# Three more slots for turned pixels in the buffer of arriving x, wv kept where x was split, and other orders from the column units to the row units

**Trace summary.** The page is one execution under the profiler, slowest core; times in us unless marked ns, Lnnn a source line. Parts: engine busy times, 40 slices in busy tenths (PEclk is TensorE's granted clock), DMA queues, the critical chain, the costliest instruction groups (busy, mean ns, idle before and its releaser), DMA issues.

```text
span 475.9 us, 12651 instructions; the slowest of 8 cores (467.4 to 475.9 us)
## 1 busy us (share of the span) xinstructions
PE 450.8 (95%) x4896; PEld 424.8 (89%) x4896; DVE 361.6 (76%) x851; ACT 235.6 (50%) x701; POOL 196.9 (41%) x199
## 2 busy tenths in 40 slices
PE   4897999999999787899999999999999999999997
PEld 4687989988888676899999999999999999999996
DVE  4657989998899766777777777777787778777742
ACT  4645777777776663344444444444444444444210
POOL 1633666666665345333333333333333333333330
PEclk9768999999999978999999999999999999999999
DMA  7984999999999662677777778777768777768745
GB/s 176 279 217 115 223 253 258 265 263 255 254 237 238 171 170 75 164 210 198 197 197 194 195 200 196 197 192 201 192 200 200 199 199 202 200 200 199 200 135 198
DMA packets 62683, 96.51 MB, mean 203 GB/s; under 512 B 6304, under 2 KB 43680, under 8 KB 62624
## 3 DMA queue, kind: packets, MB, share of 16 engines
q1 hardware_dynamic: 62624, 95.71, 77.3%
HBM read 76.81 MB, written 18.87 MB: 201 GB/s over the span
## 4 chain that ended last, share of the span: by engine, by line
PE 77%; DMA 13%; DVE 2%; issue 2%; POOL 2%; ACT 2%; SPq 1%; POOLq 0%; DVEq 0%; ACTq 0%
PE v_ps L373 40%; PE y_ps L356 18%; PE score_bank L341 5%; DMA x_turned<-x_pix 4%; PE v_ps L356 4%; PE y_ps L313 3%; DMA x_turned_more<-x_pix 3%; PE v_ps L313 3%; DMA y<-x_grp 3%; DMA arrivals<-x_cols 3%; PE v_ps L341 2%; PE y_ps L319 1%; PE v_ps L319 1%; POOL x_lo L660 1%; DVE probs_turned_even L574 1%
## 5 line engine op out<-in xcount | busy, mean ns | idle before, releaser
L668 POOL TENSOR_TENSOR y_lo<-y,y_hi 128x384 fp32r<-128x384 f32 x96 | 96.8, 1010 | 186.7 <-ACT y_hi L484 184.7
L373 PE MATMUL v_ps<-y_hi,wv_hi 128*128 128x384 f32 x384 | 131.4, 342 | 3.3 <-ACT y_hi L484 2.0
L373 PE MATMUL v_ps<-y_lo,wv_hi 128*128 128x384 f32 x384 | 129.2, 336 | 0.4 <-POOL y_lo L668 0.4
L373 PE MATMUL v_ps<-y_hi,wv_lo 128*128 128x384 f32 x384 | 128.8, 335 | 0.0
L574 DVE STREAM_TRANSPOSE probs_turned_even<-probs 32x128 f32<-32x128 f32 x324 | 97.5, 301 | 6.4
L484 ACT CAST y_hi<-y 128x384 fp32r<-128x384 f32 x96 | 49.0, 514 | 103.3 <-PE v_ps L373 85.6
L356 PE MATMUL y_ps<-probs_turned_even,x_turned 96*64 96x96 f32 x1792 | 83.1, 251 | 1.5 <-DVE probs_turned_even L574 0.8
L592 DVE TENSOR_TENSOR y<-y_ps,y 128x384 f32<-128x384 f32 x96 | 76.6, 870 | 8.4 <-PE y_ps L356 8.3
L356 PEld LDWEIGHTS y_ps<-probs_turned_even,x_turned 96*64 96x64 f32 x1792 | 76.6, 139 | 6.3 <-issue 2.2
L471 ACT ACTIVATE score_bank<-score_bank,small 96x96 f32<-96x96 f32 x144 | 43.3, 300 | 73.8 <-DVE small L554 73.8
L373 PEld LDWEIGHTS v_ps<-y_hi,wv_hi 128*128 128x128 f32 x384 | 72.2, 188 | 7.3 <-issue 2.2
(11 more groups left out here) (66 smaller groups left out, 579.9 us busy)
## 6 DMA issues: line engine op xcount, KB each, us to landing
x_turned<-x_pix SPq DMA_DIRECT2D x160, 192.0 KB, 6.9
y<-x_grp SPq DMA_DIRECT2D x24, 768.0 KB, 8.5
out<-y SPq DMA_DIRECT2D x46, 384.0 KB, 3.4
arrivals<-x_cols SPq DMA_DIRECT2D x47, 192.0 KB, 6.5
x_turned_more<-x_pix SPq DMA_DIRECT2D x32, 192.0 KB, 6.4
qk<-x_cols SPq DMA_DIRECT2D x28, 192.0 KB, 6.8
y<-x_cols SPq DMA_DIRECT2D x12, 192.0 KB, 6.7
qk_line<-x_cols SPq DMA_DIRECT2D x9, 192.0 KB, 7.1
```

What stands on the lines that cost most here:

```text
L373: mm = pe.matmul(v_ps[m][:, 0:UP], w[:, k, m * P:(m + 1) * P], ys[:, k, :], start=(k == 0 and n == 0), stop=(k == KT - 1 and n == TERMS - 1))
L668: pool.tensor_tensor(y_lo[:, k, :], y[:, k, group(g)], y_hi[:, k, :].bitcast(F32), ALU.subtract)\
```

**Timings so far.**

- time, median of 3 runs: 475.83 us (474.62 to 476.32)
- the profiled execution's own time: 477.67 us
- its span, slowest core (core 5): 475.9 us
- spans of the eight cores: 467.4 to 475.9 us
- TensorE (PE) busy: 450.8 us, 95%
- VectorE (DVE) busy: 361.6 us, 76%
- ScalarE (ACT) busy: 235.6 us, 50%
- GpSimd (POOL) busy: 196.9 us, 41%
- mean granted TensorE clock, core 5: 0.971

**Task.**

```python
# x: (8, 512, 96, 96); C = 512, q and k have 64 channels
q = einsum('bchw,oc->bohw', x, wq) + bq
k = einsum('bchw,oc->bohw', x, wk) + bk
v = einsum('bchw,oc->bohw', x, wv) + bv
att_h = softmax(einsum('bchw,bcgw->bwhg', q, k))   # within a column w
out_h = einsum('bcgw,bwhg->bchw', v, att_h)
att_w = softmax(einsum('bchw,bchg->bhwg', q, k))   # within a row h
out_w = einsum('bchg,bhwg->bchw', v, att_w)
return gamma[0] * (out_h + out_w) + x
```

**Patch.** Three further slots for turned pixels lie over the first three quarters of `arrivals`, used from line 86 to the end of the columns and the first row unit; the last two units of arriving x get fixed chunks, some of them in the part of `qk` that isn't written yet. wv arrives in the place of its own low part, over the split x; ScalarE scales and rounds it in one instruction, VectorE makes the low part in place, and GpSimd no longer touches it. Units 22 to 25 are turned by TensorE against an identity that GpSimd makes (into the bank of their scores, then copied by VectorE) in place of nine block transposes of VectorE. The scores of unit 25 come after the mixing of unit 23, the staging of q and k for the first row units is divided, and the order of the small steps around there is another. The diff, cut (`t == 1` and `t < 2` also have their steps in another order on ScalarE and VectorE):

```diff
+    LAST = 3
+    LAST_FROM = W - 10
...
+    ON_PE = range(W // 4 - 2, W // 4 + 2)
...
+            x_turned_more = sb("x_turned_more", [P, TURNED - KEPT, C], F32, columns_only)
+            probs_turned_odd = sb("probs_turned_odd", [P, LINES, L], F32, columns_only)
             arrivals = sb("arrivals", [P, KT * C], F32, columns_only)
-            probs_turned_odd = sb("probs_turned_odd", [P, LINES, L], F32, columns_only)
-            x_turned_more = sb("x_turned_more", [P, TURNED - KEPT, C], F32, columns_only)
         wv_hi = sb("wv_hi", [P, KT, C], F32R)
+        with ExitStack() as wv_only:
+            wv_raw = sb("wv_raw", [P, KT, C], F32, wv_only)
         wv_lo = sb("wv_lo", [P, KT, C], F32R)
         y_hi = sb("y_hi", [P, KT, UP], F32R)
         y_lo = sb("y_lo", [P, KT, UP], F32R)
-        sb("beyond_columns", [P, KT * C + UP + 2 * C - 2 * KT * UP])
-        wv_raw = arrivals[:, :].rearrange("p (k c) -> p k c", k=KT)
+        beyond_columns = sb("beyond_columns", [P, KT * C + UP + 2 * C - 2 * KT * UP])
+        ident = beyond_columns[0:L, 2 * P:2 * P + L]
+        x_turned_last = arrivals[:, :].rearrange("p (n c) -> p n c", c=C)
...
-            free = range(len(x_slots)) if chunk_at(n)[0] <= COLS - TAIL else range(SLOTS)
+            t = chunk_at(n)[0]
+            free = ([3, 4, 5, 9] if t == COLS - 1 else [0, 1, 2, 8] if t == COLS - 2 else
+                    [s for s in range(len(x_slots)) if s < SLOTS or t <= COLS - TAIL + s - SLOTS])
             s = min(free, key=lambda s: filled[s])
             x_slot.append(s)
             chunk_before.append(filled[s])
             filled[s] = n
+        turned_slots, slot_line = [], [-1] * (TURNED + LAST)
+        for line in range(W + H):
+            free = (range(KEPT) if line >= W + LINES else
+                    range(TURNED + LAST) if line >= LAST_FROM else range(TURNED))
+            s = min(free, key=lambda s: slot_line[s])
+            turned_slots.append(s)
+            slot_line[s] = line
...
+        on_top = [1 if n and u < ON_PE[0] else 0 for u, n in enumerate(place)]
+        pixel_rows = [[slice(0, L), slice(P - L, P)][n] for n in on_top]
+        summed_rows = [[slice(0, L), slice(0, P)][n] for n in on_top]
...
                     sp.wait_ge(mix_done, turned_line_before(line) + 1)
+                elif turned_slot(line) >= TURNED:
+                    sp.wait_ge(*x_split(*chunk_at(last_chunk_under(turned_slot(line)))))
...
-                sp.wait_ge(*x_split(COLS - 1, KT - 1))
+                sp.wait_ge(proj_done, COLS * KT)
                 sp.dma_start(wv_raw[:, k, :], wv_tiles[:, k, :]).then_inc(wv_in[k], 16)
...
-            for t in range(COLS):
+            for t in range((LAST_FROM - TURNED) // LINES):
                 for j in range(LINES):
                     load_turned(t * LINES + j + TURNED)
                     if t + AHEAD < COLS - 2:
                         load_x(t + AHEAD, j)
                     elif COLS - 2 <= t + AHEAD - 1 < COLS:
                         load_x(t + AHEAD - 1, j)
-                    if t == COLS - 4:
-                        load_wv(j)
-            for line in range(COLS * LINES + TURNED, (COLS + 2) * LINES):
+            for line in range(LAST_FROM, (COLS + 2) * LINES):
                 load_turned(line)
+                if line == LAST_FROM + LAST - 1:
+                    load_wv(0)
+                    load_wv(1)
+                elif line == W - 1:
+                    load_wv(2)
+                    load_wv(3)
...
-                    pe.wait_ge(probs_done, unit_before(u) + 1)
+                    pe.wait_ge(turn_done if unit_before(u) in ON_PE else probs_done, unit_before(u) + 1)
...
+            def turn(u):
+                if u == ON_PE[0]:
+                    pe.wait_ge(ident_made, 1)
+                pe.wait_ge(probs_done, u + 1)
+                for j in range(LINES):
+                    mm = pe.transpose(scores_of[u][:, j, :], probs[:, j, :], ident)
+                mm.then_inc(turned_in_bank, 1)
...
-                if g == 0 and k == 0 and m == 0:
-                    pe.wait_ge(wv_hi_done, KT)
-                    pe.wait_ge(wv_lo_done, KT)
+                if g == 0 and m == 0:
+                    pe.wait_ge(wv_hi_done, k + 1)
+                    pe.wait_ge(wv_lo_done, k + 1)
...
-                scores(t + 2)
+                if t < COLS - 1:
+                    scores(t + 2)
                 if t + 3 < COLS:
                     for k in range(KT):
                         project_hi(t + 3, k)
                     for k in range(KT):
                         project_lo(t + 3, k)
+                if t + 1 in ON_PE:
+                    turn(t + 1)
                 for j in range(LINES):
                     mix(t, j)
+            scores(COLS + 1)
             for j in range(LINES):
                 mix(COLS, j)
+            turn(COLS + 1)
...
-                act.wait_ge(wv_scaled, k + 1)
+                act.wait_ge(wv_in[k], 16)
                 act.wait_ge(proj_done, COLS * KT)
-                act.copy(wv_hi[:, k, :], wv_raw[:, k, :]).then_inc(wv_hi_done, 1)
-            def stage_row(g):
-                act.wait_ge(scores_done, COLS + g)
+                act.activation(wv_hi[:, k, :], wv_raw[:, k, :], ACT.Copy, scale=gamma_col).then_inc(wv_hi_done, 1)
+            def stage_q(g):
                 if g == 0:
                     act.wait_ge(*x_split(COLS - 1, KT - 1))
+                    act.wait_ge(qk_out, COLS)
+                else:
+                    act.wait_ge(scores_done, COLS + g)
                 act.copy(qk_line[:, :].rearrange("p (j w) -> p j w", w=W), by_rows(qk[:, :], g))
+            def stage_k(g):
+                act.wait_ge(scores_done, COLS + g)
...
-                if COLS - 1 <= u < UNITS - 1:
-                    stage_row(u + 1 - COLS)
+                if u != COLS + 1 and COLS <= u < UNITS - 1:
+                    stage_q(u + 1 - COLS)
+                    stage_k(u + 1 - COLS)
...
-                    exps(t + 2)
+                    if t == COLS - 3:
+                        stage_k(0)
+                    if t < COLS - 1:
+                        exps(t + 2)
                     if t + 3 < COLS:
                         take_qk(t + 3)
+                    if t == COLS - 4:
+                        stage_q(0)
                     if t + 4 < COLS:
                         split_x(t + 4, 0)
                     take_column(t * LINES + 1)
                     for k in range(1, KT):
                         if t + 4 < COLS:
                             split_x(t + 4, k)
-                if t >= COLS - 3:
-                    split_wv(t - (COLS - 3))
+                if t == COLS - 2:
+                    split_wv(0)
+                    split_wv(1)
             take_column(W - 1)
-            split_wv(KT - 1)
-            act.wait_ge(wv_lo_done, KT)
-            for k in range(KT):
-                split_y(0, k)
+            exps(COLS + 1)
+            split_y(0, 0)
+            stage_q(2)
+            stage_k(2)
+            split_wv(2)
+            split_y(0, 1)
+            split_wv(3)
+            split_y(0, 2)
+            split_y(0, 3)
...
+                if u in ON_PE:
+                    dve.wait_ge(turned_in_bank, u - ON_PE[0] + 1)
+                    dve.tensor_copy(turned_of[u][0:L, :, :], scores_of[u]).then_inc(turn_done, 1)
+                    return
...
+            def split_wv(k):
+                dve.wait_ge(wv_hi_done, k + 1)
+                dve.scalar_tensor_tensor(out=wv_lo[:, k, :], in0=wv_raw[:, k, :], scalar=gamma_col,
+                                         in1=wv_hi[:, k, :].bitcast(F32), op0=ALU.mult, op1=ALU.subtract)\
+                   .then_inc(wv_lo_done, 1)
...
                     take_column(t * LINES - 2)
-                    row_max(t + 2)
+                    if t < COLS - 1:
+                        row_max(t + 2)
                 turn(t + 1)
                 if t == 0:
                     take_column(0)
-                if t < 2:
+                if t == 0:
                     row_max(t + 2)
                 if t < 2:
                     stage_column(t + 3)
+                if t == 1:
+                    row_max(t + 2)
+                if t == COLS - 1:
+                    split_wv(0)
                 take_column(t * LINES if t >= 1 else 2)
+                if t == COLS - 1:
+                    split_wv(1)
                 if 2 <= t < COLS - 3:
                     stage_column(t + 3)
-                divide(t + 2)
+                if t < COLS - 1:
+                    divide(t + 2)
             take_column(W - 2)
+            row_max(COLS + 1)
             for j in range(LINES):
                 add_row(W + j)
+            divide(COLS + 1)
             turn(COLS + 1)
+            split_wv(2)
+            split_wv(3)
...
-            pool.wait_ge(small_in, 16 * 3)
-            for k in range(KT):
-                pool.wait_ge(wv_in[k], 16)
```

(44 more changed lines are left out.)

**Outcome.** The edit saved 1.0% of the run time.

The changed kernel took 470.85 us (median of 4 runs, 469.82 to 471.77) beside 476.07 us for the kernel before (4 runs, 474.62 to 478.87) on the same chip: ratio 0.9895, 95% interval 0.9849 to 0.994, so 5.0 us less, between 2.9 and 7.2 us.

What follows compares the result with a forecast made beforehand. TensorE was taken to bound the kernel; savings of 5.0 + 1.5 + 0.7 + 0.5 less 3.7 us of added turns gave 4.0 us off 475.8, so 471.8 us, range 467.5 to 476.5.

Steps and rivals of the forecast that it cites:

- what can be won: TensorE from 150 to 200 us: 9.2 us idle plus 4.2 us of low clock, together 13.4 us.
- Nine slots for turned pixels in place of six: 160 to 180 us: pixels land before their mixing, most of 3.1 us idle and the low clock behind go, about 5.0 us.
- The turns on TensorE: Four units turned on TensorE instead of VectorE: 0.92 us a unit, at most 3.7 us added on the bounding engine.
- wv off GpSimd: 170 to 190 us: with turning off VectorE, shortens the tail of waits by perhaps 1.5 us, low clock by 0.7 us.
- Lesser waits of 150 to 160 us: Where the last x arrives late, 150 to 160 us: 0.5 us saved.
- The wait for the first rest of x: 190 to 200 us: this wait of 1.3 us keeps its order and stays.
- The feared case: Turns wait in TensorE's queue for probabilities, the last behind four row additions on VectorE; idle and low clock return: 478 us.

**Why the prediction came out right, and what in it was off.**

The main cause: from 155 to 180 us the kernel before was held by two limits of nearly one length, the transfers of turned pixels and, behind them, VectorE with its block transposes, and the change lifts both, the first by three more slots for turned pixels, the second by turning four units on TensorE. With the three slots taken out of the changed kernel it took 474.5 us, with the turns of its four units put back on VectorE 473.5 us, beside 470.2 us for the changed kernel and 476.5 us for the one before on that chip; the slots and transfers alone, put into the kernel before, gave 475.0 us. So neither part alone brings the gain. That they bring more together than the sum of each is less sure. By the medians it is 1.5 us (slots alone) and 2.0 us (all but the slots) against 6.2 us for both; by the ratios it is 1.6 and 3.1 us against 6.9 us, and against 5.0 us in the result above, with intervals that reach 1.7 to 3 us to either side. The traces give the same sign, counted as idle time and low clock of TensorE from 150 to 200 us, mean of eight cores, one profiled execution each:

| kernel | idle | low clock | turns on TensorE | together |
|---|---|---|---|---|
| before | 7.7 us | 3.4 us | none | 11.1 us |
| slots and transfers alone | 6.8 us | 2.8 us | none | 9.6 us |
| changed, without the three slots | 5.3 us | 2.9 us | 1.9 us | 10.0 us |
| changed, turns back on VectorE | 6.3 us | 3.0 us | none | 9.3 us |
| changed, two executions | 3.6 and 3.9 us | 1.0 and 1.8 us | 1.9 us | 6.5 and 7.6 us |

The two parts come to 1.5 and 1.1 us, both together to 3.5 to 4.6 us. The waits say the same: without the slots the chain runs through pixels' transfers again, and with the turns on VectorE that engine is busy 19.26 of 20 us (160 to 180 us, slowest core) while TensorE idles. What the new orders of the small steps bring by themselves isn't shown. With the slots and transfers alone, TensorE's longest wait, 2.5 us, stood at a unit of scores that the change also moves to a later place, so a part of what is booked to VectorE here can be the order's.

- The kernel is bound by TensorE, and what can be won is its idle time and low clock between 150 and 200 us, 13.4 us. Right in kind. The 13.4 us are those of the slowest core; on the mean of eight cores it was 11.1 us before and 4.6 us after.
- Nine slots for turned pixels in place of six take the waits for pixels away, with the low clock behind them: 5.0 us. The mechanism was right: of the waits for pixels, 1.6 to 3.8 us on each core of the kernel before between 155 and 178 us (not counting waits of 0.2 to 1.6 us on four of them for which the profile names no releaser), the changed kernel shows none, and on its slowest core the stretch from 160 to 170 us is full at full clock. But the 5.0 us were booked to the slots alone, and this step failed: alone, with the transfers of the change, they gave 1.5 us. The sign of it was there: between 165 and 170 us of the kernel before, VectorE was busy 4.79 of 5 us while TensorE, waiting for pixels, was busy 2.69. Within the changed kernel, where VectorE is relieved, taking them out cost 4.3 us.
- The turns on TensorE cost up to 3.7 us, and they and wv off GpSimd save waits at 170 to 190 us, 1.5 us and 0.7 us of clock. The cost was sized too high: a unit of four turns took 0.43 us from its start to that of the next products (161.45 to 161.88 us), the last one, at a lower clock, 0.6 us, all four together 1.9 us. The estimate had taken a unit of scores, 0.92 us. And what the turns save was sized too low: by these terms moving them was a loss of 1.5 us, while putting them back on VectorE, in the changed kernel's order of steps, cost 3.3 us. Each of the four units frees VectorE of 2.81 us for a copy of 0.55 us, and with the turns back TensorE waited 2.6 us for copies of y that stand behind them on VectorE.
- The two errors, too much for the slots, too little for the turns, come from writing limits in parallel as a sum, and they nearly cancel: 471.8 us forecast, 470.85 measured. That the size came out so near was luck in this part.
- Lesser waits of 150 to 160 us, where the last x arrives late, 0.5 us. Right: the idle time there fell from 0.8 to 0.4 us on the mean of eight cores, and from 1.1 us (core 5 before) to 0.3 us (core 1 after) on the slowest.
- The wait for the first rest of x, 1.3 us, stays. It stays: 0.84 us on the slowest core, 0.5 to 1.7 us on all, as the load, 6.2 us long, is still issued behind the mixing of a row unit.
- The feared case, the last turn waiting behind four additions of rows, came about: TensorE idles 1.95 us for the division of 177.39 us, on every core between 1.7 and 2.0 us, and the clock is 0.77 of full in 175 to 180 us on the slowest core (two of the eight kept full clock). It was too small to undo the rest: before, the same place had 1.99 us of waiting for the high part of y, and 0.4 us more for the low part.
- wv off GpSimd was counted as part of the shorter tail. With wv back on GpSimd the kernel took 470.65 us (467.0 to 473.6), so that part bought nothing here that can be seen.

The clock: on the slowest core of the kernel before, TensorE's granted clock fell to 0.50, its lower level of 1.2 GHz, in the stretch of 170 to 175 us, after 2.3 us of idling in the 5 us ahead; on that of the changed kernel it stayed at 1.00 through both, and between 150 and 200 us it fell only around the 1.95 us wait near 176 us. The Trainium skill, on the page "TensorE: Matmul & The Clock Gate", section "What's actually happening", states that the throttled state is the default and activity releases it; the trace agrees in that the clock fell behind idle time and came back under work. Not every wait costs clock, though: cores 4 and 7 of the kernel before idled 4.1 and 4.2 us between 160 and 175 us and were granted 1.00 throughout.

**What to carry to other kernels.**

When an engine waits for one thing, look how busy the others are in that same stretch before booking the wait as gain: an engine that is busy 4.79 of 5 us there may be the next limit, and then the wait is worth only the distance to it, here 1.5 us where 5.0 were booked. Undoing one part of a change at a time and doing one part alone give different prices where limits lie in parallel (for the slots 4.3 and 1.5 us here); take both. The Trainium skill, on the page "Perfetto Trace Analysis", section "Optimization Strategy", says that the most contended engine can change over a kernel's regimes; the trace of the kernel with the turns left to VectorE agrees, with VectorE busy 96% of 160 to 180 us and TensorE 100% of 200 to 440 us, in the row units.

**What the runs showed of the hardware.**

A turn on TensorE was cheaper than a product of about its size. The timeline of the changed kernel, core 1, a unit of scores and a unit of turns, and VectorE's copy of a turned unit:

```profile
160.70 0.92 PE L372 MATMUL v_ps<-k_line,qk 128*96 128x96 f32 x8
161.45 0.49 PE L381 MATMUL score_bank<-beyond_columns,probs 96*96 96x96 f32 x4
...
178.98 0.56 DVE L642 COPY probs_turned_even<-score_bank 96x384 f32<-96x384 f32 x1 [1.03 <-PE score_bank L381]
```

Four products of scores in f32 leave eight records in the trace; four turns of f32 leave four and take about half the time, 0.49 us beside 0.92. On VectorE the same unit is nine block transposes of some 0.30 us, 2.81 us together. The Trainium skill, on the page "VectorE: DVE Perf Modes", section "The three transpose paths", says that VectorE turns only blocks of 32 x 32 while TensorE turns a whole matrix and leaves it in PSUM; the trace agrees, with nine transposes to a unit on the one and a copy of 0.56 us out of the bank on the other.

The granted clock also drops for stretches that the change doesn't touch, differently on each core of one execution (0 to 8.0 us of cost in the first 150 us of the kernel before), so spans of single profiled executions can differ by more than the change does.
